# Which of an instruction's waits stands first: a conditioned two-layer transformer kernel on one core

**Profiler page.** The page is one execution under the profiler, slowest core; times in us unless marked ns, Lnnn a source line. Parts: engine busy times, 40 slices in busy tenths (PEclk is TensorE's granted clock), DMA queues, the critical chain, the costliest instruction groups (busy, mean ns, idle before and its releaser), DMA issues.

```text
span 262.3 us, 5045 instructions
## 1 busy us (share of the span) xinstructions
PE 231.7 (88%) x1814; PEld 179.4 (68%) x1814; DVE 205.2 (78%) x422; ACT 144.0 (55%) x288; POOL 107.8 (41%) x183
## 2 busy tenths in 40 slices
PE   6599977988997898789599999999989599899992
PEld 2479555655665566457469999999977467677782
DVE  5578998888987988975652968787999887998742
ACT  2410561379678778767659839515634617373620
POOL 8366254252436006527236091176047471840000
PEclk9887997999999999999979999999999979999999
DMA  6860000006200000012001000000000000001012
GB/s 213 339 224 2 1 1 0 2 0 216 112 0 9 0 2 5 2 18 109 2 5 37 8 0 0 2 0 2 0 0 2 2 1 2 0 0 42 0 43 77
DMA packets 3641, 9.75 MB, mean 37 GB/s; under 512 B 536, under 2 KB 920, under 8 KB 3360
## 3 DMA queue, kind: packets, MB, share of 16 engines
q1 hardware_dynamic: 3616, 9.41, 10.0%
HBM read 8.23 MB, written 1.05 MB: 35 GB/s over the span
## 4 chain that ended last, share of the span: by engine, by line
PE 69%; DVE 12%; ACT 6%; issue 5%; DMA 4%; POOL 2%; SPq 1%; DVEq 0%; POOLq 0%; ACTq 0%
PE ring L771 11%; PE ring L773 10%; PE ring L772 10%; PE ring L777 8%; PE pv L878 6%; PE ring L832 5%; PE ring L1048 4%; DVE nm L1154 4%; PE pv L1063 3%; PE psx L908 3%; PE psx L858 3%; DMA stage_b<-in_wqkv 2%; PE psx L1038 2%; ACT qstk L650 2%; DMA qstk<-stage_a 2%
## 5 line engine op out<-in xcount | busy, mean ns | idle before, releaser
L1154 DVE TENSOR_REDUCE nm<-ring 128x2 f32<-128x512 f32 x64 | 41.2, 687 | 3.2 <-PE ring L832 1.9
L589 ACT ACTIVATE ps<-psx 128x1024 f32<-128x1024 f32 x32 | 31.0, 1024 | 8.7 <-PE psx L858 8.6
L771 PE MATMUL ring<-wqkv_hi,xm_hi 128*128 128x512 f32 (+1 forms) x64 | 24.1, 377 | 0.7 <-DVE stage_b L1403 0.5
L832 PE MATMUL ring<-kstk,qstk 64*128 64x256 f32 x128 | 16.0, 324 | 9.5 <-DVE nm L1154 7.7
L579 ACT ACTIVATE xmt<-ring,mod 128x256 f32<-128x256 f32 x16 | 8.2, 562 | 26.1 <-PE ring L777 26.1
L773 PE MATMUL ring<-wqkv_hi,xm_lo 128*128 128x512 f32 (+1 forms) x64 | 22.4, 350 | 0.0
L772 PE MATMUL ring<-wqkv_lo,xm_hi 128*128 128x512 f32 (+1 forms) x64 | 22.4, 350 | 0.0
L832 PEld LDWEIGHTS ring<-kstk,qstk 64*128 64x128 f32 x128 | 10.4, 188 | 17.4 <-DVE nm L1154 11.9
L435 POOL TENSOR_TENSOR rstd<-ve,half_neg 128x2 f32<-128x2 f32 x12 | 9.1, 758 | 29.9 <-DVE ve L1123 26.7
L771 PE MATMUL ring<-xm_hi,w_sb 128*128 128x256 f32 x64 | 18.6, 291 | 0.4 <-ACT ps L688 0.4
L479 POOL TENSOR_TENSOR qn<-qk 128x512 f32<-128x512 f32 x8 | 8.2, 1046 | 25.2 <-DVE qk L1259 12.8
(11 more groups left out here) (196 smaller groups left out, 682.6 us busy)
## 6 DMA issues: line engine op xcount, KB each, us to landing
stage_a<-in_wada SPq DMA_DIRECT2D x3, 512.0 KB, 8.5
xs<-in_x SPq DMA_DIRECT2D x4, 256.0 KB, 7.5
stage_a<-in_wfc SPq DMA_DIRECT2D x1, 1024.0 KB, 4.7
stage_b<-in_wfc SPq DMA_DIRECT2D x1, 1024.0 KB, 7.4
out<-x SPq DMA_DIRECT2D x4, 256.0 KB, 2.0
stage_b<-in_wqkv SPq DMA_DIRECT2D x1, 768.0 KB, 6.2
stage_a<-in_wqkv SPq DMA_DIRECT2D x1, 768.0 KB, 4.3
row<-in_rows SPq DMA_DIRECT2D x1, 394.0 KB, 7.8
```

Source lines behind the costliest of these rows:

```text
L589: a.activation(ps[:, n % 4], psx[:, n % 2], ACT.Exp).then_inc(exp_done, 1)
L771: mm(dst, lhs[0], rhs[0], start=start, stop=False)
L832: last = mm(dst[par][:, qc * L:(qc + 1) * L], qstk[rows_, b % 2, p, qc * P:(qc + 1) * P], kstk[rows_, b % 2, p, :], start=True, stop=not w ...
L1154: v.tensor_reduce(nm[:, :, par, p], bank(key).rearrange("p (q n) -> p q n", q=TB), AX.X, ALU.max, negate=True).then_inc(ring_dve, 1)
```

**Old kernel.**

- median of 3 runs: 264.31 us
- the three runs: 264.31, 264.39, 261.11 us
- the profiled execution: 264.05 us, its span 262.3 us
- mean granted TensorE clock: 0.967
- busy: PE 88%, PEld 68%, DVE 78%, ACT 55%, POOL 41%

**Computes.**

```python
# block 0: modulated by a condition, cosine attention with 16 heads of 16, then a GELU MLP
qn = q / max(|q|, 1e-12) * sm ; kn = k / max(|k|, 1e-12)
scores = einsum('bhqd,bhkd->bhqk', qn, kn) + attn_bias
x = x + (softmax(scores) @ v) @ Wproj.T * gamma1        # with _ln(x) * (scale1 + 1) + shift1 in front
x = x + (gelu(h @ Wfc1.T + bfc1) @ Wfc2.T + bfc2) * gamma2
# block 1: rms norm scaled by a condition, cosine attention with 4 heads of 64 and rotary positions
q, k = rope(scale_for_cosine_sim(q, k))
x = softmax(where(mask, q @ k.T, -1e30)) @ v @ out_w.T + x
```

**Modification.** The steps, their instructions and the table are the same. Changed is the order in which waits stand in the code, and so which of them the instruction carries itself; and the two banks of a pair of products for the maxima are claimed one by one, the second just ahead of the second matmul. In the sums, the wait between the two reductions is gone; the one behind them stays.

```diff
@@ square1 (GpSimd)
-                    pool.wait_ge(*emptied(("qk1", t)))
                     if t >= TB:
                         pool.wait_ge(*full(("T1", t - TB)))
+                    pool.wait_ge(*emptied(("qk1", t)))
@@ turnq0, and turnk0 in the same way (ScalarE)
-                    if i_ == 0 and b >= 2:
-                        act.wait_ge(s_full, PAIRS * (b - 1))
                     for u in range(2):
                         key = ("qT", t, u)
                         act.wait_ge(*full(key))
+                        if i_ == 0 and u == 0 and b >= 2:
+                            act.wait_ge(s_full, PAIRS * (b - 1))
@@ qk1 (ScalarE)
+                    if t >= TB:
+                        act.wait_ge(rope_done, t - TB + 1)
                     act.wait_ge(*full(("qk1", t)))
                     if t < TB:
                         act.wait_ge(qn_ready, NT)
                     else:
                         act.wait_ge(cos_done, t - TB + 1)
-                        act.wait_ge(rope_done, t - TB + 1)
@@ PE
             def qk_products(kind, b, i, key):
+                dst = claim(key)
                 pe.wait_ge(xm_ready, norm_no[(kind, b)] + 1)
-                dst = claim(key)
...
             def max_scores(b, p, with_bias):
 
-                if p == 0:
-                    for w in ("qT", "kT"):
-                        pe.wait_ge(*emptied((w, TB * b + 1, 1)))
-                dst = [claim(("mx", b, p, par)) for par in range(2)]
+                dst = []
                 for qc in range(TB):
                     for par in range(2):
+                        if qc == 0:
+                            dst.append(claim(("mx", b, p, par)))
+                        if p == 0 and (qc, par) == (0, 0):
+                            for w in ("kT", "qT"):
+                                pe.wait_ge(*emptied((w, TB * b + 1, 1)))
                         rows_ = head_rows(par)
...
             def project(key, n, w):
+                pe.wait_ge(at_ready, n + 1)
                 dst = claim(key)
-                pe.wait_ge(at_ready, n + 1)
...
@@ gamma: the claim moves ahead of rows_ready
@@ turnq0, turnk0
-                        if t == 0:
-                            pe.wait_ge(const_ready, 2)
-                        pe.wait_ge(stk_hi, t + 1)
-                        pe.wait_ge(stk_lo, t + 1)
...
                             dst = claim((name[4] + "T", t, u))
+                            if u == 0:
+                                pe.wait_ge(stk_lo, t + 1)
+                                pe.wait_ge(stk_hi, t + 1)
+                            if (t, u) == (0, 0):
+                                pe.wait_ge(const_ready, 2)
@@ turn1
+                        pe.wait_ge(rope_done, t + 1)
                         dst = claim(("T1", t))
-                        pe.wait_ge(rope_done, t + 1)
@@ score1
+                        pe.wait_ge(*emptied(("T1", TB * b + 1)))
                         pe.wait_ge(exp_done, n - 1)
-                        pe.wait_ge(*emptied(("T1", TB * b + 1)))
@@ VectorE: row_max; proj0 in the same way (full ahead of emptied)
+                dve.wait_ge(*full(key))
                 if b >= 1 and (p, par) == (0, 0):
                     dve.wait_ge(shp_ready, b)
-                dve.wait_ge(*full(key))
@@ sums0, and rsums1 in the same way
                         dve.wait_ge(sq_ready, t + 1)
-                        step(v.tensor_reduce(ss[:, t % TB, :], qn[:, t % TB, :].rearrange("p (h d) -> p h d", d=D0),
-                                             AX.X, ALU.add))
+                        ins = v.tensor_reduce(ss[:, t % TB, :], qn[:, t % TB, :].rearrange("p (h d) -> p h d", d=D0),
+                                          AX.X, ALU.add)
+                    step(ins)
```

More of the change, by code:

```diff
@@ L946, in walk @@
                     if name == "gamma":
+                        dst = claim(("gam", b))
                         pe.wait_ge(rows_ready, 1)
@@ L950, in walk @@
                             pe.wait_ge(const_ready, 4)
-                        dst = claim(("gam", b))
                         for part, stop in ((at_hi, False), (at_lo, True)):
@@ L1311, in _ @@
                 if name == "proj0":
+                    dve.wait_ge(*full(("pj", b)))
                     dve.wait_ge(*emptied(("gam", b)))
-                    dve.wait_ge(*full(("pj", b)))
                     gam1 = gam[:, b, 0:C].unsqueeze(1).to_broadcast([P, TB, C])
@@ L1346, in _ @@
                         dve.wait_ge(sq1_ready, t + 1)
-                        step(v.tensor_reduce(ss[:, t % TB, 0:2 * H1], qn[:, t % TB, :].rearrange("p (h d) -> p h d", d=D1),
-                                             AX.X, ALU.add))
+                        ins = v.tensor_reduce(ss[:, t % TB, 0:2 * H1], qn[:, t % TB, :].rearrange("p (h d) -> p h d", d=D1),
+                                          AX.X, ALU.add)
+                    step(ins)
                     if b >= 1:
```

**Outcome.** New time over old: 0.9887, so faster.

| | before | changed |
|---|---|---|
| median | 265.67 us | 262.01 us |
| runs | 22, from 261.11 us | 22, from 258.14 us |
| ratio | | 0.9887, 95% interval 0.9852 to 0.9922 |
| the profiled execution | 264.05 us, span 262.3 us | 260.38 us, span 258.6 us |
| mean granted TensorE clock in it | 0.967 | 0.967 |

The change makes the kernel 1.1% faster; 2.4 us off had been forecast, 3.0 us (1.13% of 265.67) came. The ratio is taken over the faster executions of both kernels, without the one of 539 us, and so is not that of the two medians, which lie 3.7 us apart.

What follows compares the result with a forecast made beforehand. PE was taken to bound most of the program, with some 0.14 us per pair lost to its round trip with VectorE. Savings of 1.4 + 0.65 + 0.35 + 0.1, less 0.1, gave 261.7 us from 264.05, range 260.5 to 262.4.

Steps and rivals of the forecast that it cites:

- the stretch on which the forecast was to stand or fall with 1 us: From 38 to 114 us of the profile: the forecast is wrong if this shortens by less than 1 us.
- Part 1: Late waits carried by the instruction instead of standing separately: 0.06 us each on PE, 0.07 us on VectorE, ScalarE and GpSimd.
- Part 2: Pairs of products for the maxima, banks claimed one by one: 14 hand-overs on the chain, 1.4 us saved (0.8 to 1.8).
- my high bound of 0.13: Most a hand-over at the pairs could save, in us, before VectorE, at 1.22 us per pair, becomes the bound.
- the average of 0.10: Saving in us taken per hand-over at the pairs, between 0.06 (the wait alone) and 0.13 (VectorE's limit).
- The pairs off the pattern: 18 pairs where PE is already the bound and banks are free in time, or nearly: costed at nothing.
- Part 3: Other moved waits on the chain: 11 on PE for 0.65 us, 5 on the other engines for 0.35 us.
- places where changes meet: Where two changes meet one stretch of idle time, such as a hand-over and the wait behind it: 0.1 us taken off.
- Part 4: In the sums, the second reduction follows the first by 0.60 instead of 0.72 us: 0.1 us saved, once on the chain.
- Rival 1: PE's half-speed clock stretches, up to 1.7 us each, vanish or are added; chance 0.17 for fewer, 0.09 for more.
- Rival 2: The wait's place does not matter; only the first matmul's head start and the sums remain: 263.6 us, chance 0.07.
- Rival 3: Slower: a pair's matmuls no longer start together on both array halves, 0.12 us per pair, about 266.0 us; chance 0.04.

Runs made afterwards that it cites:

- pairs_late_first: The kernel before, both banks of a pair still claimed ahead of the first matmul, but the late wait carried by that matmul; ratio 0.9954 to before.
- ring_separate: The changed kernel with every wait for a ring bank made a separate instruction, banks still claimed one by one; ratio 0.9943 to before, 1.26 us per pair.

**Why the prediction was right, and where it was not.**

**What bounds the kernel.** The round trip between PE and VectorE at the pairs: confirmed by the 0.14 us issue pieces that turned into none, and by the pair's time. From the first to the last of the maxima, the stretch on which the forecast was to stand or fall with 1 us, the change takes 2.18 us less (72.54 to 70.36).

**Part 1.** 0.06 us for a late wait on PE: 1.346 to 1.284 us per pair in pairs_late_first, the same number, in every run of pairs.

**Part 2.** 1.4 us for the pairs, 1.37 measured. The inside of it was otherwise. Each hand-over in a run of pairs gained 0.15 us, above my high bound of 0.13, for VectorE does a pair in 1.20 us, the lower end of what I had read. The four batches shortened by 51.58 - 49.71 = 1.87 us; 0.50 were lost between and behind them, 0.33 of that to GpSimd's roots, which I had not named as late next. Of the reason given for the average of 0.10 (what comes behind a pair cannot always use it) the direction was right, but both of its terms were larger, and that they met at 1.37 was luck in part. The pairs off the pattern cost nothing, as forecast: where both banks were free, the four matmuls still take 0.50 us.

The rule of the Trainium skill weighed there ("TensorE: Matmul & The Clock Gate", section "The mechanism") had the halves of the array side by side, so that the head start would free nothing. ring_separate measures the head start by itself: 0.08 us. The rule does not speak against this, and the traces agree with it (the first two matmuls of a pair start 0.004 us apart). What I had drawn from it fails: the third matmul works in the rows of the first and came 0.19 us behind it, so the first, once out of the way, does free time for bank 0. I had also read the four matmuls as 0.28 us each, which is the median over all; in a hand-over the first two are recorded at 0.35 and 0.38.

**Part 3 is the step that was mis-sized.** 0.65 us for 11 places on PE: 0.24 measured from the first maxima on. At least one place, the transpose at 33.29, lies ahead of that, where the profiles differ by more than that (the first reduction came at 38.4 to 41.0 us). On the other engines 0.35 forecast, 0.44 measured. That an issue piece lies on the chain did not mean that shortening it by 0.06 moves the end by 0.06: in the one stretch that I followed, between batch 0 and 1, another chain was close behind; for the other places this is not shown. And I had taken off 0.1 us for places where changes meet; in fact the pairs and the rest together gain 0.31 us more than apart.

**Part 4.** 0.1 us forecast, 0.0 measured. The second reduction does start 0.60 us behind the first, but the next instruction ends with GpSimd's product as before. The rule of the Trainium skill on the drain ("VectorE: DVE Perf Modes", section "The DRAIN you can't avoid"), which I had turned down, named the right result; the rows show another reason for it than a drain, since the start-to-start time did change (0.72 to 0.60 us).

**The sum** of 2.4 us against 2.36 in the table and 2.7 ± 0.4 in the times: right by terms that err in both directions (parts 3 and 4 too high by 0.4, the meeting of the changes too low by 0.4), and to that extent by luck.

**The rivals.** Rival 1: five stretches at half speed in both profiles; over all runs 5.4 on the average before (47 runs) and 5.7 for the change (33 runs). By these the clock gave nothing, and 0.3 x 1.2 = 0.4 us would be what it took. For the 22 runs of before beside the result no clock is on record, so it may hold some tenths of the 3.0 us there. One stretch costs 1.2 us, less than my bound of 1.7. Rival 2 is refuted by pairs_late_first. Rival 3: the matmuls' mean rose from 324 to 334 ns, since the first of a pair now often runs alone, but in a run of pairs this time lies beside the reductions; where both banks are free, the four take 0.50 us as before.

**What to carry to other kernels.**

Where two engines hand buffers to and fro, look at which wait of an instruction comes last, and see that the instruction carries it itself: 0.06 us per hand-over here, and 0.1 us more for one further instruction in between. Claim buffers as late as possible, just ahead of the instruction that needs each: the head start was worth more (0.08) than the place of the wait. Outside such a tight loop, count the shortening of an issue piece on the chain as an upper bound of what it can give, since little over a third of it (0.24 of 0.65) is what came.

**What the hardware showed that was not expected.**

- An instruction on VectorE with 16 elements per partition took 0.42 to 0.81 us and ended 0.03 us after GpSimd's product of 512 elements, in all four batches of block 1 and all thirteen profiles; the same kind of work takes 0.17 us when GpSimd is idle (the next two instructions). Its duration in the profile is mostly a wait that no view shows as one.
- A fulfilled wait instruction between a late wait and the matmul costs 0.10 us of issue (0.14 to 0.24), twice the 0.05 us at which such an instruction is recorded.
- In the pairs two matmuls on the same half of the array followed one another at 0.19 to 0.22 us, while those on the two halves started 0.004 us apart. With the first of the four out of the way, the third, on its half, ended 0.08 us sooner after the second's start.
- The half-speed stretches wander: with the same program, from 3 to 9 per run, at other places each time, and each costs 1.19 ± 0.11 us. The spread of the runs is mostly this.
